# Dense expert layer: token weights reach the partitions through DRAM broadcasts instead of TensorE, and routing runs two blocks ahead

## The diff under test

The three-part split and the seven `wide` matmuls go, with their PSUM bank, their 0/1 matrix and ScalarE's three copies. The [expert, token] tile is now 8 rows of f32. The DMA queue of SyncE stores it to DRAM (`wexp`), waits for the store, and then makes ten loads that broadcast its rows over partitions into SBUF: two for `xw` (64 partitions x 4 x 512 f32 each) and eight for the mixed chunks (42 partitions x 512 f32 each). Those tiles, the token rows and the transposed weights have three buffers, each with semaphores of its own. Routing runs two blocks ahead, so the blocks are unrolled by three, and two blocks are routed before the first. The gate's PSUM gets three banks in place of two. The padding store `pad_pages`, issued by the same queue, now follows the last block's spread.

```diff
-    SHARED = ("x0", "x1", "r0", "r1", "x2", "r2", "x3")
+    R = 3
+    LOOPS = (BLOCKS - 5) // R
+    wexp = nc.dram_tensor("wexp", (NE, TILES * P), F32).ap()
...
-        wtt = sb("wtt", [24, 2, W], BF16)
+        wtt = sb("wtt", [NE, R, W])
+        wide_x = sb("wide_x5", [P, R, 4, W])
...
-        ps_g = kit.ps(c, "ps_g5", [P, 2, W])
+        ps_g = kit.ps(c, "ps_g5", [P, 3, W])
-        ps_w = kit.ps(c, "ps_w5", [P, W])
...
+            def spread(n, b):
+                here = bass.ds(n * W, W)
+                kit.hold(sp, s["wtt_out"], n + 1)
+                sp.dma_start(wexp[:, here], wtt[:, b]).then_inc(s["w_stored"], 16)
+                kit.hold(sp, s["w_stored"], n * 16 + 16)
+                if not isinstance(n, int) or n >= R:
+                    kit.hold(sp, s["xw_ready"], n * 4 - 4 * (R - 1))
+                    kit.hold(sp, s["hid_p"], n * MIXED - MIXED * (R - 1))
+                for odd in range(2):
+                    got = wexp.rearrange("(k two) w -> two k w", two=2)[odd:odd + 1, :, here]
+                    sp.dma_start(wide_x[64 - 64 * odd:P - 64 * odd, b], got.to_broadcast([64, 4, W])).then_inc(x_spread[b], 16)
+                for j in range(3):
+                    for m, e in enumerate(range(j, NE, 3)):
+                        sp.dma_start(wide_r[REST * j:REST * j + REST, b, m], wexp[e:e + 1, here].to_broadcast([REST, W])).then_inc(r_spread[b], 16)
+            for n in range(R):
+                spread(n, n)
+            with sp.Fori(1, 1 + LOOPS) as i:
+                for b in range(R):
+                    spread(i * R + b, b)
+            for n in range(R + LOOPS * R, BLOCKS):
+                spread(n, n % R)
             sp.wait_ge(s["pad_ready"], 1)
             pad_pages(sp, pad, xs, s["padded"])
...
-                kit.hold(pool, s["wide_out"], i * MIXED + j + 1)
+                if j == 0:
+                    kit.hold(pool, r_spread[b], use[0] * (16 * NE) + 16 * NE)
...
-                pool.tensor_tensor(hid[r, j], up[r, j], wide_s[r, j], ALU.mult).then_inc(s["hid_p"], 1)
+                pool.tensor_tensor(hid[r, j], up[r, j], wide_r[r, b, j], ALU.mult).then_inc(s["hid_p"], 1)
...
-                dve.tensor_tensor(xw[:, k], ps_w[:], flt[:, b], ALU.mult).then_inc(s["xw_ready"], 1)
+                if k == 0:
+                    kit.hold(dve, x_spread[b], use[0] * 32 + 32)
+                dve.tensor_tensor(xw[:, k], wide_x[:, b, k], flt[:, b], ALU.mult).then_inc(s["xw_ready"], 1)
...
-                        {3: ranked, 4: powers, 5: shares, 6: weights, 7: parts}.get(j, lambda n: None)(i + 1)
+                        {3: ranked, 4: powers, 5: shares, 6: weights}.get(j, lambda n: None)(i + 2)
...
-                    if j < len(SHARED):
-                        wide(i, SHARED[j], b)
...
-                        if j == 9:
-                            turn_weights(i + 1)
+                        if j == 8:
+                            turn_weights(i + 2)
...
-            turn_rows(0)
-            router(0, 0)
-            turn_weights(0)
+            for n in range(2):
+                if n > 0:
+                    kit.hold(pe, s["wtt_out"], n)
+                turn_rows(n)
+                router(n, n)
+                turn_weights(n)
```

More of the change, by code:

```diff
@@ L896, in dense_experts @@
         ln2 = sb("ln2", [P, 1])
-        spreadf = sb("spreadf", [24, ROWS])
-        spread = sb("spread", [24, 4, P], BF16)
-        spreadr = sb("spreadr", [24, NE, REST], BF16)
         iota = sb("iota5", [P, T, NE])
@@ L907, in dense_experts @@
         fl = sb("fl5", [P, T, 2, D])
-        flt = sb("flt", [P, 2, W])
+        flt = sb("flt", [P, R, W])
         lg = sb("lg5", [P, T, NE])
@@ L920, in dense_experts @@
         wt = sb("wt5", [P, T, NE])
-        rest = sb("rest5", [P, T, NE])
-        wb = sb("wb5", [P, 2, T, NE], BF16)
-        w3 = sb("w3_5", [P, T, 3, NE])
-        wtt = sb("wtt", [24, 2, W], BF16)
+        wtt = sb("wtt", [NE, R, W])
+        wide_x = sb("wide_x5", [P, R, 4, W])
         xw = sb("xw5", [P, 4, W])
@@ L927, in dense_experts @@
         up = sb("up5", [P, MIXED, W])
-        wide_s = sb("wide5", [P, MIXED, W])
+        wide_r = sb("wide_r5", [P, R, MIXED, W])
         hid = sb("hid5", [P, SL, W])
@@ L938, in dense_experts @@
         names = ("w_in ready sq_ready var_ready fl_ready flt_done flt_out router lg_out gap_ready th_ready w_ready wtt_done wtt_out "
-                 "ups gated upped wide wide_out xw_ready hid_p down od_out o_done acc_ready out pad_ready padded").split()
+                 "ups gated upped w_stored xw_ready hid_p down od_out o_done acc_ready out pad_ready padded").split()
         s = {n: sem(n + "_5") for n in names}
+        x_spread = [sem(f"x_spread{b}_5") for b in range(R)]
+        r_spread = [sem(f"r_spread{b}_5") for b in range(R)]
         block = kit.block(c)
@@ L959, in dense_experts @@
                 at += n
-        LOADS = 10 + len(w2_loads)
+        LOADS = 9 + len(w2_loads)
         @block.sync
         def _(sp):
-            for dst, src in ((ident[:], a["ident"]), (wr[:], a["moe0_wr"]), (ln2[:], a["ffn_ln2"]), (spreadf[:], a["moe0_spread"])):
+            for dst, src in ((ident[:], a["ident"]), (wr[:], a["moe0_wr"]), (ln2[:], a["ffn_ln2"])):
                 sp.dma_start(dst, src).then_inc(s["w_in"], 16)
@@ L1013, in flat_rows, with hidden, block_of @@
                 pool.tensor_tensor(fl[:, :, 1], x, bcast(rs[:], D), ALU.mult).then_inc(s["fl_ready"], 1)
-            def hidden(i, j):
-                r = slice(0, size[j])
+            def hidden(i, j, use):
+                r, b = slice(0, size[j]), use[1]
                 kit.hold(pool, s["upped"], i * CH + j + 3)
-                kit.hold(pool, s["wide_out"], i * MIXED + j + 1)
+                if j == 0:
+                    kit.hold(pool, r_spread[b], use[0] * (16 * NE) + 16 * NE)
                 kit.hold(pool, s["down"], spent(j, i))
-                pool.tensor_tensor(hid[r, j], up[r, j], wide_s[r, j], ALU.mult).then_inc(s["hid_p"], 1)
-            def block_of(i, two=True, three=True):
+                pool.tensor_tensor(hid[r, j], up[r, j], wide_r[r, b, j], ALU.mult).then_inc(s["hid_p"], 1)
+            def block_of(i, use, three=True, four=True):
                 for j in range(MIXED):
-                    hidden(i, j)
-                if two:
-                    flat_rows(i + 2)
+                    hidden(i, j, use)
+                if three:
+                    flat_rows(i + 3)
                 addends(i)
-                if three:
-                    squares(i + 3)
+                if four:
+                    squares(i + 4)
             squares(0)
             flat_rows(0, later=False)
[L1033 to L1040, removed]
+            for n in range(1, 3):
+                squares(n)
+                flat_rows(n)
+            squares(3)
+            block_of(0, (0, 0))
+            with pool.Fori(0, LOOPS) as i:
+                for b in range(1, R + 1):
+                    block_of(i * R + b, (i + b // R, b % R))
+            for n in range(BLOCKS - 4, BLOCKS):
+                block_of(n, divmod(n, R), three=n + 3 < BLOCKS, four=False)
         @block.vector
@@ L1049, in _ @@
             dve.sem_inc(s["down"], PAIRS + 1)
-            dve.sem_inc(s["xw_ready"], 1)
             dve.sem_inc(s["od_out"], 1)
             dve.tensor_tensor(fold[:], ident[:, 0:D], ident[:, D:P], ALU.add)
[L1053 to L1056, removed]
             dve.tensor_copy(iota[:], iotai[:]).then_inc(s["ready"], 1)
@@ L1108, in weights, with hidden @@
                 dve.drain()
[L1109 to L1124, removed]
+                dve.tensor_tensor(wt[:], hot[:, 0], hot[:, 1], ALU.add).then_inc(s["w_ready"], 1)
+            def hidden(i, j):
                 r = slice(0, size[j])
@@ L1129, in hidden, with weighted @@
                 dve.tensor_tensor(up[r, j] if j < MIXED else hid[r, j % SL], ps_u[r, j % 3], gate[r, j % 4], ALU.mult).then_inc(s["upped"], 1)
-            def weighted(i, k, b):
-                kit.hold(dve, s["wide"], i * len(SHARED) + SHARED.index(f"x{k}") + 1)
-                dve.tensor_tensor(xw[:, k], ps_w[:], flt[:, b], ALU.mult).then_inc(s["xw_ready"], 1)
+            def weighted(i, k, use):
+                b = use[1]
+                if k == 0:
+                    kit.hold(dve, x_spread[b], use[0] * 32 + 32)
+                dve.tensor_tensor(xw[:, k], wide_x[:, b, k], flt[:, b], ALU.mult).then_inc(s["xw_ready"], 1)
             def output(i):
@@ L1140, in output, with block_of @@
                 dve.tensor_tensor(rows, acc[:], ps_r[:, 0:T * D].rearrange("p (t d) -> p t d", t=T), ALU.add).then_inc(s["out"], 1)
-            def block_of(i, b, before=True, after=True, two=True):
+            def block_of(i, use, before=True, after=True, three=True):
                 for j in range(CH):
-                    if j in (0, 1, 4, 6):
-                        weighted(i, (0, 1, 4, 6).index(j), b)
-                    hidden(i, j, b)
```

(80 more changed lines are left out.)

## The computation

```
flat = _rmsnorm(x, ln2_w).reshape(-1, 64)             # 16384 tokens
probs = softmax(flat @ router_w.T)
tp, ti = top_k(probs, 2)
tp = tp / (sum(tp) + 1e-09)
weights = sum(tp[..., None] * one_hot(ti, 8), axis=1)  # token x expert
for e in range(8):
    hh = silu(flat @ w1[e].T) * (flat @ w3[e].T)       # 170 hidden columns
    out = out + weights[:, e:e + 1] * (hh @ w2[e].T)
```

## Baseline

| what | value |
|---|---|
| median time | 3513.17 us |
| profiled execution: time, span | 3505.89 us, 3504.1 us |
| granted TensorE clock, mean of the span | 0.779 |
| 1700 to 1800 us of the span, in the stage: TensorE busy | 98.08 of 100 us at granted clock 1.00 |
| the same: VectorE, ScalarE, GpSimd busy | 64.69, 43.36, 30.40 us |
| the same: DMA share | 0.00 |

### Profiler output for the unedited kernel

The page is one execution under the profiler, slowest core; times in us unless marked ns, Lnnn a source line. Parts: engine busy times, 40 slices in busy tenths (PEclk is TensorE's granted clock), DMA queues, the critical chain, the costliest instruction groups (busy, mean ns, idle before and its releaser), DMA issues. The chain is left out here.

```text
span 3504.1 us, 65998 instructions
## 1 busy us (share of the span) xinstructions
PE 2405.4 (69%) x18076; PEld 1477.8 (42%) x18076; DVE 1937.6 (55%) x4793; ACT 1241.2 (35%) x2447; POOL 1430.0 (41%) x1574
## 2 busy tenths in 40 slices
PE   2555567987888868999999975545324432599890
PEld 1333334765666653333333322223113321488790
DVE  2222222336888856666666656988878885011114
ACT  0111112324666644444444436666721110122220
POOL 6777770003333322332333210000005777477772
PEclk9777778998999989999999987767655555555655
DMA  1111110011000012000000002221210000345545
GB/s 28 25 25 24 25 25 12 21 27 32 19 0 0 0 46 94 0 0 0 0 0 0 0 5 72 93 88 68 112 50 18 26 25 26 83 129 134 132 108 144
DMA packets 195165, 150.31 MB, mean 43 GB/s; under 512 B 123143, under 2 KB 167205, under 8 KB 189955
## 3 DMA queue, kind: packets, MB, share of 16 engines
q1 hardware_dynamic: 117868, 90.86, 8.7%
q0 software_dynamic: 30720, 29.62, 3.4%
q10 hardware_dynamic: 46487, 28.82, 2.9%
HBM read 104.63 MB, written 46.73 MB: 43 GB/s over the span
## 5 line engine op out<-in xcount | busy, mean ns | idle before, releaser
L168 POOL DMA_INDIRECT gath<-in_emb,rows_now x384 | 395.7, 1030 | 128.5 <-issue 128.5
L2282 POOL DMA_INDIRECT ys_dram<-y,to x320 | 314.6, 983 | 128.4 <-issue 91.5
L1196 ACT ACTIVATE gate<-ps_g 128x512 f32<-128x512 f32 (+2 forms) x352 | 210.0, 597 | 373.1 <-PE ps_u L1265 283.8
L1020 POOL TENSOR_TENSOR hid<-up,wide 126x512 f32<-126x512 f32 (+1 forms) x96 | 121.4, 1265 | 476.2 <-PE ps_d L1293 452.4
L1948 POOL DMA_INDIRECT xs_dram<-rows,slot_now x256 | 264.5, 1033 | 115.0 <-issue 113.7
L1265 PE MATMUL ps_u<-xw,w 64*128 64x512 f32 x512 | 279.5, 636 | 0.0
L1264 PE MATMUL ps_g<-flt,w 64*128 64x512 f32 x512 | 279.3, 635 | 0.1
L1129 DVE TENSOR_TENSOR hid<-ps_u,gate 128x512 f32<-128x512 f32 x256 | 173.2, 687 | 160.6 <-ACT gate L1196 131.3
L293 PE MATMUL ps_t<-ident,ys 128*128 128x128 f32 x64 | 17.4, 428 | 235.4 <-DVE ys L244 235.4
L1293 PE MATMUL ps_d<-hid,w 128*64 128x512 f32 x512 | 172.0, 618 | 0.0
L1487 POOL TENSOR_TENSOR rs<-var,half 128x16 f32<-128x16 f32 x8 | 25.0, 3129 | 359.7 <-DVE var L1644 359.7
(11 more groups left out here) (392 smaller groups left out, 6553.2 us busy)
## 6 DMA issues: line engine op xcount, KB each, us to landing
Bb<-bc_dram SPq DMA_DIRECT2D x16, 1024.0 KB, 4.6
Cb<-bc_dram SPq DMA_DIRECT2D x16, 1024.0 KB, 5.6
w<-in_moe_w ACTq DMA_DIRECT2D x160, 96.0 KB
w<-in_moe_w SPq DMA_DIRECT2D x160, 96.0 KB
xs_dram<-pad SPq DMA_DIRECT2D x8, 1320.0 KB, 13.9
x<-xs_dram SPq DMA_DIRECT2D x80, 132.0 KB
bc_dram<-bc ACTq DMA_DIRECT2D x32, 256.0 KB, 2.0
got<-ys_dram SPq DMA_DIRECT2D x16, 512.0 KB, 5.4
```

Of the source, the lines that this page charges most:

```text
L168: pool.indirect_dma_start(gath[:, b, n, t, :], None, a[f"emb{n + 2}"], bass.IndirectOffsetOnAxis(ap=rows_now[:, b, n, t:t + 1], axis=0), b ...
L1020: pool.tensor_tensor(hid[r, j], up[r, j], wide_s[r, j], ALU.mult).then_inc(s["hid_p"], 1)
L1196: act.activation(gate[r, j % 4], ps_g[r, (j + b) % 2], ACT.Silu).then_inc(s["gated"], 1)
L2282: pool.indirect_dma_start(ys.rearrange("p t d -> (p t) d"), bass.IndirectOffsetOnAxis(ap=to[:, b, t:t + 1], axis=0), y[:, b, t, :], None, ...
```

## Forecast, written ahead of the run

The prediction took TensorE to bound the stage: 81 us saved over 32 blocks, less 11 us for a second routing and 5 us of new stalls, gives 65 us less, 3448 us, range 3425 to 3480.

## Timing with the edit

Run time went up by 1.1%.

The kernel became slower: 3548.49 us (median of 4 runs, 3545.41 to 3553.34) against 3513.03 us, a ratio of 1.0107 with a 95% interval of 1.0094 to 1.0120. The profiled execution's span went from 3504.1 to 3543.6 us.

A forecast was written before the change was run, and what follows sets the result against it.

The forecast's parts named there:

- TensorE bounds this stage, and what leaves its stream shortens the block: Steady stage, TensorE busy 98 of 100 us: seven spreading matmuls and a bank wait leave, 2.5 us a block, 81 us over 32.
- The broadcasts stay hidden: DMA loads, 1.7 MB per block: 13 to 15 us with store and issues, against a block of about 20.8 us.
- A second routing ahead of the first block costs 11 us: Before the first block: routing of 10 us plus about 1 us of transposes and copy lies on the path, 11 us lost.
- The padding, now last, should mostly fit: End of the stage: the padding's eight transfers have about two blocks, 45 us, left to run in.
- 0.1 to 0.3 us of new stalls a block, 5 us in all: Steady blocks: allowance for new stalls because VectorE works in order and is fuller.
- If the loads are slow, a spread takes 24.5 us and sets the block, 3563 us: Strongest opposing case: loads at the padding's pace take 18 us, adding 39 us over 32 blocks; slower overall had chance 0.08.

## Afterwards

### Why the prediction was wrong

The prediction was 3448 us (3425 to 3480) and faster. The kernel took 3548 us, 1% slower than before.

**The main cause: a jump back in VectorE's program, with its code fetched behind the new loads, and a TensorE that loses its full clock in its waits for VectorE.** The new loop runs over three blocks. At every jump back VectorE stood still, 8.2 us on average, for no tile. In 600 us of the stage the instruction queue moved 42 packets where it moved none before. With VectorE's code written out straight, and nothing else changed, the stop vanished and the kernel took 3463 us, 85 us less than the changed kernel and 50 less than before the change. Straight code still moved 21 instruction packets, so what costs is a fetch that the engine has to wait for. The old loop, over two blocks, moved no packet, and VectorE's idle times in its blocks with and without a jump differed by less than 0.1 us. That the longer body makes the difference is likely but not shown: no run changed its length alone.

**Why 8 us: the fetch stands behind the broadcasts.** With each broadcast load cut to one partition, loop and fetch unchanged, the stop was at most 2.7 us and the time 3510 us. With full loads and the transposes moved to chunk 10, the jump fell just ahead of the loads, and the stop was 2.4 to 2.6 us. In the changed kernel, with the jump in their midst, one stop of 7.5 us lasted from 1729.37 to 1736.90. While VectorE stood, that trace has no instruction packet before 1734 us, one between 1734 and 1736 and one between 1736 and 1738, when most of the loads had passed.

The Trainium skill, "Runtime: NRT & Kernel Launch", section "Instruction fetch mechanics", says that a taken branch whose target is out of the fetched window waits for a DMA of that code before it goes on. These traces agree, in that VectorE stands at the jump and code moves meanwhile, and they give a price: 2.4 to 2.7 us ahead of the loads or without them, and 7.1 to 9.3 us in the midst of the 1.7 MB. That data transfers delay the fetch is read from these runs alone.

**The second part: the wait before the weights' transposes.** The change also moved those transposes on TensorE from chunk 9 to chunk 8. TensorE, relieved of seven matmuls, now arrives there before VectorE has finished the routing, and waits 1.6 us a block (before: 0.17). In the changed kernel a stretch of up to 4 us at 1.2 GHz came after most of these waits, the same matmul taking 1.19 us and not 0.69, and the clock of the 600 us was 0.92 where it had been 1.00. With the transposes moved to chunk 10, loop and loads kept, that wait was gone (1.2 us a block before an expert matmul came in its place), the clock was 1.00, the stop was 2.4 to 2.6 us, and the kernel took 3454 us.

**Either repair alone removes most of the loss.** The eight combinations, of which seven were measured (few loads: each broadcast cut to one partition):

| transposes | VectorE's code | full loads | few loads |
|---|---|---|---|
| chunk 8 | loop | 3548 us, clock 0.92 (the change) | 3510 us, clock 0.95 |
| chunk 8 | straight | 3463 us, clock 1.00 | 3464 us, clock 1.00 |
| chunk 10 | loop | 3454 us, clock 1.00 | 3455 us, clock 1.00 |
| chunk 10 | straight | 3449 us, clock 1.00 | not run |

Either repair alone gives back 85 or 94 of the 100 us between the change and the best cell. Neither changes one thing only. The later transposes also shift the loads, so that the jump falls ahead of them. Straight code also shortens the wait: from the router's scores to the weights VectorE takes 8.6 us (median) and not 9.0, and TensorE waits 1.5 us and not 1.6 to 1.9.

So the table does not show that the jump itself lowers the clock. The length of the wait goes with it as well. In the 600 us of the stage, the lower clock followed 14 of 17 waits of 1.82 to 1.93 us in the changed kernel, and 16 of 26 such waits with few loads, in blocks with and without a jump. With straight code it followed none of the waits of up to 1.78 us; of two longer ones, 1.88 us with full loads and 1.89 us with few, it followed the first. In the changed kernel it also followed all eight waits of 4.0 to 6.1 us behind VectorE's long stop. What decides after a wait of 1.9 us is not settled.

**Step by step.**

- "TensorE bounds this stage, and what leaves its stream shortens the block": right for the work. 2.5 us a block less 0.1 to 0.3 us of stalls was forecast, so blocks of 20.9 to 21.1 us. With straight code and the transposes at chunk 10, blocks took 63.7 / 3 = 21.2 us. That this kernel took 3449 us, the forecast's number, is partly luck: 2.1 us for each of 32 blocks, less 9 us for the second routing, makes some 57 us of the 64 that it gained; the rest came outside the steady blocks.
- "The broadcasts stay hidden": right for the data. From the store to the last packet a spread took about 14 us, where 13 to 15 were forecast. VectorE never waited for a load, and with the transposes at chunk 10 the kernel took 3454 us with the loads and 3455 without. Wrong in what shares the DMA engines with them: the engines' own code was not on the list.
- "A second routing ahead of the first block costs 11 us": the first expert matmul came at 1333.3 us where it had come at 1324.5, so 9 us.
- "The padding, now last, should mostly fit": right, though 32 us and not 45 were left. Its transfers were issued from 2077.1 to 2085.1 us and landed in at most 23.8 us, while TensorE came to the last block's output rows at 2109.2, and the next stage's first long wait stayed at 8.9 us (8.8 before).
- "0.1 to 0.3 us of new stalls a block, 5 us in all": this is the step that failed. It allowed for VectorE being in order and fuller, and had no term for its jump back or for a lower clock. Three blocks took 74.6 us, 24.9 each, where the matmuls that left would have made it 20.8: 4.1 us of new stalls a block. Of these 3.6 went with the two repairs (63.7 us for three blocks). Two of their sources could be read from the diff: a loop body half again as long on VectorE, and transposes one chunk earlier on TensorE while VectorE's routing stayed where it was.
- "If the loads are slow, a spread takes 24.5 us and sets the block, 3563 us": the time came near that, but by another way. A spread took about 14 us and set nothing; with the loads almost gone and all else kept, the kernel still took 3510 us.

### What to carry to other kernels

When a change lengthens a loop's body, count an engine's code among the things that may have to be moved, and look in the trace for a stop that comes once per turn of the loop, ahead of its first instruction, with no tile waited for. Large transfers that are harmless to the data's own schedule can still delay that fetch, so place them where no engine jumps, or write the loop out. When work leaves TensorE, check where it next meets an engine that did not get faster: here waits of 1.9 us were often followed by a stretch at the lower clock, and the block then took 23.5 us and not 22.1.

### What the runs showed of the hardware

- A jump back on VectorE cost 2.4 to 2.7 us ahead of the broadcasts or without them, and 7.1 to 9.3 us in the midst of 1.7 MB of them. In the loop over two blocks before the change, blocks with and without a jump differed by less than 0.1 us in VectorE's idle times.
- A broadcast load of 512 KB landed in 8.0 us, and 85 to 93 GB/s of them beside full compute cost no time where no jump fell among them: 3454 us with them, 3455 us with one partition each.
- TensorE's clock over 600 us was 1.00 with a wait of 1.5 us on average in each block of 21.6 us, and 0.92 to 0.95 with waits of 1.6 to 1.9 us on average and a jump back in every third block. In straight code a single wait of 1.88 us was followed by 1.2 GHz too, so the jump is not needed for it.
